# Mixture-of-experts tiles in two runs, the first from 24 of the 32 batches

### Which function is being tuned?

```python
x = x + xattn(layernorm(x), ctx)
xf = layernorm(x).reshape(-1, 128)
logits = xf @ router_w.T                       # (4096, 8)
top_vals, top_idx = jax.lax.top_k(logits, 2)
probs = softmax(top_vals)
for e in range(8):
    w = sum(where(top_idx == e, probs, 0))
    h = gelu(xf @ w1[e].T + b1[e], approximate=False)   # 512 wide
    out = out + w[:, None] * (h @ w2[e].T + b2[e])
x = x + out
```

### What was edited?

The tiles come in two runs. The first run is 40 full tiles of the rows of rounds 0 to 5 (24 batches); their table is worked out by VectorE in the last three slots of the attention loop. The tile stage starts on them when the rows of rounds 3 to 5 have landed. The steps of rounds 6 to 8, and the second table (31 tiles of what rows are left, those of the 24 batches first), are put between the tiles 0 to 31 on each engine. SyncE stores all eight pads at tile 32. The table is read eight entries per load instruction instead of one. The ratio of rounds 6 to 8 is taken on GpSimd as a power of e, in place of ScalarE's Exp. ScalarE issues the loads of the results of the first six groups of four batches during tiles 58 to 69, VectorE adds five of those groups between tiles, and only the others are left behind the last tile.

```diff
-TABLE = TILES + 5
+FIRST_ROUNDS = 6
+FIRST_BATCHES = ROUNDS[FIRST_ROUNDS]
+FIRST = FIRST_BATCHES * SEQ * TOPK // P - EXPERTS
+REST = TILES - FIRST
+OLD_TILES = FIRST + EXPERTS + 7
+FIRST_GROUPS = FIRST_BATCHES // GB
+FOUND_AT = OLD_TILES + 3
...
+        def table_values(engine, row, t, high):
+
+            return nc.values_load_multi_w_load_instructions(row[0:1, t:min(t + BULK, FIRST if t < FIRST else TILES)], engines=(engine,),
+                                                            min_val=0, max_val=high,
+                                                            skip_runtime_bounds_check_because="counts of at most TOKENS rows bound it")[1]
...
 
-            sp.wait_ge(table_steps, PADS_STEP)
-            for e in range(0, EXPERTS, 2):
-                at = sp.value_load(last_row_i[0:1, e:e + 1], min_val=0, max_val=EXPERTS * REGION - P)
-                sp.dma_start(dispatch_d[bass.ds(at, P), :], pad_row[:]).then_inc(pads_sent, 16)
-            sp.wait_ge(table_steps, TABLE_STEPS)
-
-            def load_tile(t, r, reuse):
-                if reuse:
+            def load_tile(t, r, at):
+                if t >= TRING:
                     sp.wait_ge(y_sent[r], ring_count(t - TRING, r))
-                at = sp.value_load(start_of[0:1, t:t + 1], min_val=0, max_val=EXPERTS * REGION)
                 sp.dma_start(xg[r], dispatch_d[bass.ds(at, P), :]).then_inc(xg_loaded[r], 16)
 
-            def load_w1(t, r):
+            def load_w1(t, r, e):
 
                 if t >= WRING:
                     sp.wait_ge(up_done, t - WRING + 1)
-                e = sp.value_load(expert_of[0:1, t:t + 1], min_val=0, max_val=EXPERTS - 1)
                 sp.dma_start(w1_ring[r][:], w1_t.rearrange("p e f -> p (e f)")[:, bass.ds(e * FF, FF)]).then_inc(w1_loaded[r], 16)
 
+            def store_pads():
+                sp.wait_ge(table_steps, PADS_STEP)
+                for e in range(EXPERTS):
+                    at = sp.value_load(last_row_i[0:1, e:e + 1], min_val=0, max_val=EXPERTS * REGION - P)
+                    sp.dma_start(dispatch_d[bass.ds(at, P), :], pad_row[:]).then_inc(pads_sent, 16)
+
+            sp.wait_ge(table_steps, FIRST_STEPS)
+            experts = table_values(mybir.EngineType.SP, expert_of, 0, EXPERTS - 1)
+            starts = table_values(mybir.EngineType.SP, start_of, 0, EXPERTS * REGION)
             for t in range(AHEAD):
-                load_w1(t, t)
-            for r in range(ROUND - RR, ROUND):
+                load_w1(t, t, experts[t])
+            sp.wait_ge(sexp_done, UNITS * BATCH)
+            for r in range(FIRST_ROUNDS - RR, FIRST_ROUNDS):
                 rows_gone(sp, r)
-            sp.wait_ge(pads_sent, 16 * EXPERTS)
-            sp.wait_ge(idle_rows_stored, 16)
-            for t in range(AHEAD):
-                load_tile(t, t, False)
-            for t in range(AHEAD, TILES):
-                load_w1(t, t % WRING)
-                load_tile(t, t % TRING, t >= TRING)
+            for t in range(TILES):
+                if t == FIRST - BULK:
+                    store_pads()
+                if t == FIRST:
+                    sp.wait_ge(table_steps, TABLE_STEPS)
+                    for r in range(ROUND - RR, ROUND):
+                        rows_gone(sp, r)
+                    sp.wait_ge(pads_sent, 16 * EXPERTS)
+                    sp.wait_ge(idle_rows_stored, 16)
+                if t and bulk_at(t):
+                    experts = table_values(mybir.EngineType.SP, expert_of, t, EXPERTS - 1)
+                    starts = table_values(mybir.EngineType.SP, start_of, t, EXPERTS * REGION)
+                if t >= AHEAD:
+                    load_w1(t, t % WRING, experts[in_bulk(t)])
+                load_tile(t, t % TRING, starts[in_bulk(t)])
+
+            def store_out(g):
+                part = slice(GB * g, GB * (g + 1))
+                sp.wait_ge(found_added, 2 * (g + 1))
+                sp.dma_start(out[:, part, :], xs[:, part, :]).then_inc(out_stored, 16)
+
+            for g in range(FIRST_GROUPS - 1):
+                store_out(g)
             for r in range(TRING):
                 sp.wait_ge(y_sent[r], 16 * ((TILES - 1 - r) // TRING + 1))
-            found_d = result_d.rearrange("(k p b) d -> k p b d", k=TOPK, b=BATCH)
-            for g in range(GROUPS):
+            for g in range(FIRST_GROUPS, GROUPS):
                 part = slice(GB * g, GB * (g + 1))
                 for k in range(TOPK):
                     sp.dma_start(found[k][:, part, :], found_d[k, :, part, :]).then_inc(found_loaded[g], 16)
-            for g in range(GROUPS):
-                part = slice(GB * g, GB * (g + 1))
-                sp.wait_ge(found_added, 2 * (g + 1))
-                sp.dma_start(out[:, part, :], xs[:, part, :]).then_inc(out_stored, 16)
+            for g in range(FIRST_GROUPS - 1, GROUPS):
+                store_out(g)
             sp.wait_ge(out_stored, 16 * GROUPS)
...
-            send_all(8)
+            share_ratio(6)
+
+            def between(t):
+
+                if t == 2:
+                    row_scale(8)
+                    place_rows(8)
+                if 5 <= t < 13:
+                    send_next(6)
+                if t == 13:
+                    share_ratio(7)
+                if t == 16:
+                    share_ratio(8)
+                if 19 <= t < 25:
+                    send_next(7)
+                if 25 <= t < 27:
+                    send_next(8)
...
+            def load_found(t):
+
+                g, k = divmod(t - FOUND_AT, TOPK)
+                if k == 0 and g == 0:
+                    for r in range(TRING):
+                        act.wait_ge(y_sent[r], 16 * ((OLD_TILES - 1 - r) // TRING + 1))
+                part = slice(GB * g, GB * (g + 1))
+                act.dma_start(found[k][:, part, :], found_d[k, :, part, :]).then_inc(found_loaded[g], 16)
 
             copy_xg(0, 0)
             for t in range(TILES):
@@ -906,6 +972,15 @@
                 gelu(t, t % 2)
                 if t:
                     gate_y(t - 1, (t - 1) % 2, (t - 1) % TRING)
+                if t == 6:
+                    copy_rows(7)
+                    copy_normed(7)
+                if t == 7:
+                    copy_rows(8)
+                if t == 8:
+                    copy_normed(8)
+                if FOUND_AT <= t < FOUND_AT + TOPK * FIRST_GROUPS:
+                    load_found(t)
...
+                if s == LAST_SLOT - 2:
+                    pe.wait_ge(carried, FIRST_ROUNDS)
+                    routed(pe, FIRST_ROUNDS - 1, 18)
+                    nc.tensor.matmul(first_total_ps, ones_b[:], carry[:, FIRST_ROUNDS, :], start=True, stop=True).then_inc(total_done, 1)
...
+            def between(t):
+
+                if t == 1:
+                    routed(pe, 6, 1)
+                    rank(6)
+                if t == 5:
+                    routed(pe, 6, 18)
+                    turn_rows(7)
+                if t == 6:
+                    turn_rows(8)
+                if t == 7:
+                    project_router(7)
+                if t == 9:
+                    project_router(8)
+                if t == 13:
+                    routed(pe, 7, 1)
+                    rank(7)
+                if t == 17:
+                    routed(pe, 8, 1)
+                    rank(8)
+                if t == 20:
+                    pe.wait_ge(carried, ROUND)
+                    routed(pe, 8, 18)
+                    nc.tensor.matmul(total_ps, ones_b[:], carry[:, ROUND, :], start=True, stop=True).then_inc(total_done, 1)
+
+            pe.wait_ge(resid_done, BATCH)
+            pe.wait_ge(table_steps, FIRST_STEPS)
             pe.wait_ge(w2_loaded, 16 * EXPERTS)
             turn_tile(0, 0, 0, True)
-            before_e, e, next_e = None, expert_reg(0), expert_reg(1)
+            experts = table_values(mybir.EngineType.PE, expert_of, 0, EXPERTS - 1)
             for t in range(TILES):
                 up(t, t % 2)
                 if t + 1 < TILES:
                     turn_tile(t + 1, (t + 1) % 2, (t + 1) % TRING)
                 if t:
-                    down(t - 1, (t - 1) % 2, before_e)
-                before_e, e, next_e = e, next_e, (expert_reg(t + 2) if t + 2 < TILES else None)
-            down(TILES - 1, (TILES - 1) % 2, before_e)
+                    down(t - 1, (t - 1) % 2, experts[in_bulk(t - 1)])
...
+            def table_first(part):
+
+                whole = floor_ceil[:, :, 1]
+                if part == 0:
+                    dve.wait_ge(total_done, 1)
+                    link(nc.vector.tensor_copy(count, first_total_ps[0:1, :]))
+                    link(nc.vector.tensor_tensor(over.rearrange("p e k j -> p e (k j)"), spread(count, 2 * TOKENS // P),
+                                                 by_tile(tile_lim, EXPERTS), ALU.is_gt))
+                    link(nc.vector.tensor_reduce(floor_ceil, over, AX.X, ALU.add))
+                    link(nc.vector.tensor_copy(ends[0][:, 0:EXPERTS], whole))
```

(185 more changed lines are left out.)

175 lines of the change are left out of this document (81 added, 94 removed).

### What did one profiled run look like?

One profiled execution on the slowest core, in us unless ns is written; L12 is line 12 of the kernel. 1 busy time (PEld: TensorE's weight loads), 2 busy tenths in 40 slices (PEclk: granted clock), 3 DMA queues, 4 the chain that ended last, 5 costly groups with the idle time before them and its releaser, 6 DMA issues.

```text
span 477.0 us, 12407 instructions
## 1 busy us (share of the span) xinstructions
PE 347.9 (73%) x3715; PEld 274.8 (58%) x3715; DVE 267.2 (56%) x819; ACT 228.0 (48%) x536; POOL 236.6 (50%) x380
## 2 busy tenths in 40 slices
PE   2627889989888968785962007998999999889900
PEld 0214456666556655563742006998889888889800
DVE  7245788858886767584455642443444444434426
ACT  1312657848674845355441003655555555546500
POOL 7774452424275745456367720654545454445510
PEclk9999989979997988788575556999999999989955
DMA  4694525736362342011011224665555565556359
GB/s 128 153 229 148 141 79 167 145 85 168 91 180 82 110 113 61 25 50 44 25 34 40 73 78 137 185 180 167 169 169 181 169 170 169 165 165 172 106 179 349
DMA packets 57120, 63.01 MB, mean 132 GB/s; under 512 B 14109, under 2 KB 40116, under 8 KB 56896
## 3 DMA queue, kind: packets, MB, share of 16 engines
q1 hardware_dynamic: 51584, 53.22, 40.5%
q0 software_dynamic: 4320, 8.47, 5.2%
q10 hardware_dynamic: 1152, 0.53, 0.4%
HBM read 37.65 MB, written 11.88 MB: 104 GB/s over the span
## 4 chain that ended last, share of the span: by engine, by line
PE 46%; DVE 15%; SPq 15%; issue 10%; DMA 7%; ACT 3%; POOL 3%; another core or an unknown queue 1%; POOLq 0%; ACTq 0%; DVEq 0%
PE smax L1151 8%; PE sexp L1160 8%; PE smax L940 7%; PE tail L984 6%; DVE shift L1220 5%; DMA stacks<-dispatch_d 3%; SPq L488 3%; SPq L495 3%; SPq L496 3%; PE feed L931 3%; SPq L489 2%; PE feed L1019 2%; SPq L411 2%; POOL dispatch_d L645 2%; PE sexp L948 2%
## 5 line engine op out<-in xcount | busy, mean ns | idle before, releaser
L1220 DVE TENSOR_REDUCE shift<-smax 128x4 f32<-128x512 f32 x128 | 86.4, 683 | 50.7 <-PE smax L940 47.8
L786 ACT ACTIVATE probs<-sexp 128x512 f32<-128x512 f32 x128 | 73.8, 593 | 37.0 <-PE sexp L948 31.7
L715 POOL DMA_INDIRECT result_d<-y_out,stacks x71 | 70.5, 992 | 37.7 <-issue 35.8
L1582 DVE TENSOR_TENSOR probs<-smax,b_cols 128x512 f32<-128x512 f32 x71 | 49.1, 691 | 64.8 <-PE smax L1151 51.7
L1151 PE MATMUL smax<-probs,w_ring 128*128 128x128 f32 x568 | 81.4, 288 | 3.0 <-ACT probs L891 1.7
L645 POOL DMA_INDIRECT dispatch_d<-rows_out,row_i x64 | 62.7, 980 | 37.1 <-DVE shift L1220 13.7
L1160 PE MATMUL sexp<-w_sb,probs 128*128 x568 | 78.1, 281 | 0.7 <-ACT probs L895 0.7
L1151 PEld LDWEIGHTS smax<-probs,w_ring 128*128 128x128 f32 x568 | 71.3, 197 | 9.5 <-issue 7.4
L940 PE MATMUL smax<-stacks 64*128 64x128 bf16 x512 | 54.9, 239 | 23.4 <-DVE shift L1220 11.8
L1160 PEld LDWEIGHTS sexp<-w_sb,probs 128*128 128x128 f32 x568 | 70.3, 194 | 1.9 <-issue 0.9
L940 PEld LDWEIGHTS smax<-stacks 64*128 64x128 bf16 x512 | 32.2, 102 | 52.8 <-DVE shift L1220 25.3
(11 more groups left out here) (191 smaller groups left out, 519.8 us busy)
## 6 DMA issues: line engine op xcount, KB each, us to landing
w_ring<-w_t_dram SPq DMA_DIRECT2D x71, 256.0 KB
stacks<-kpart SPq DMA_DIRECT2D x48, 128.0 KB
stacks<-qpart SPq DMA_DIRECT2D x48, 128.0 KB
stacks<-dispatch_d SPq DMA_DIRECT2D x71, 65.0 KB
stacks<-result_d SPq DMA_DIRECT2D x16, 256.0 KB, 5.7
ctx<-ctx_t_dram SPq DMA_DIRECT2D x8, 256.0 KB, 3.0
w_sb<-w_t_dram SPq DMA_DIRECT2D x8, 256.0 KB
out_dram<-xs SPq DMA_DIRECT2D x8, 256.0 KB, 5.8
```

Of the source, the lines that this page charges most:

```text
L715: nc.gpsimd.indirect_dma_start(out=result_d, out_offset=bass.IndirectOffsetOnAxis(ap=xg[r][:, D + 1:D + 2].bitcast(U32), axis=0), in_=y_ou ...
L786: nc.scalar.activation(dst, sexp[hp][:], ACT.Exp).then_inc(exp_done, 1)
L1220: nc.vector.tensor_reduce(shift4[n % 2][:, hp, 0, 4 * m:4 * m + 4], smax[hp][:], AX.X, ALU.max, negate=True).then_inc(max_taken, 1)
L1582: nc.vector.tensor_tensor(biased[i].rearrange("p (c t) -> p c t", c=FC), up_ps[i].rearrange("p (c t) -> p c t", c=FC), bias, ALU.add).then ...
```

### What were the times without the change?

| what | value |
|---|---|
| time, median of 3 runs | 475.11 us (471.68 to 475.81) |
| the profiled execution's own time | 479.09 us |
| span of its profile | 477.0 us |
| mean granted TensorE clock, share of full speed | 0.87 |
| TensorE busy | 347.9 us, 73% |
| VectorE busy | 267.2 us, 56% |
| ScalarE busy | 228.0 us, 48% |
| GpSimd busy | 236.6 us, 50% |

### Did it help?

The edit saved 5.3% of the run time.

The changed kernel took 453.11 us, median of 10 runs (447.38 to 456.68), against 475.46 us (471.68 to 478.43, 10 runs). The ratio is 0.9474, 95% interval 0.9421 to 0.9528; it is taken over undisturbed runs alone and so is not the quotient of the two medians. The change made the kernel 22 us faster by the medians, 25 us by the ratio. I had forecast 440 us, so 35 us faster, with a range of 428 to 452: the median lies 1 us above it, the ratio's 450.5 us inside.

The account below looks back on a forecast made before the run. The prediction took TensorE, busy 46.31 of 50 us, to bound the tile stage. Its terms, -27 + 5 - 8 = -30, led from 475 to 445 us; hoped-for VectorE slack made it 440, range 428 to 452.

Parts of the forecast that it names:

- Start of the tiles: Idle gap of TensorE before the first tile: tiles start near 262 us instead of near 289, removing about 27 us.
- The tail: After the last tile: with four loads and three groups left, about 15 us instead of 23.4, 8 less.
- The tile stage: The 71 tiles, about 165 us: some 5 us longer, routing work adding about 6 (TensorE) and 5 (VectorE), fewer issues returning 6.
- The gain of cheaper register loads: Tile stage: fewer issue instructions on SyncE give back at most 7%, or 11 us; counted as 6.
- The last step from the sum to the forecast: From 445 to 440 us: half of the tile stage's added delays may hide in VectorE's slack, busy 21.18 of 50 us.
- The rival: Tiles 0 to 31: in-order engines held up over 1.2 us per tile, 38 us lost, 478 us; no separate chance given.

### Why was the prediction right in sign and too high in size?

**The measured outcome.** The kernel went from 475.46 to 453.11 us (ratio 0.9474, 0.9421 to 0.9528). In the profiles the tiles start 26.8 us earlier, the tail is 9.7 us shorter and tiles 32 to 69 run 10.6 us faster; 25.1 us of this are given back in tiles 0 to 31. The largest single cause of what is given back is that GpSimd now issues two indirect DMAs per tile, 1.3 us apart, and TensorE's semaphore updates then come up to 5 us late, so that every engine waits. Eight such sends added to tiles that had none cost 10.7 us; the same sends moved away from tiles 5 to 13 brought those from 25.9 to 18.7 us, all routing steps left in place. Against the 2.02 us of tiles 32 to 69, tiles 0 to 31 lose 33 us; sixteen sends at 0.9 to 1.3 us each make an estimated 14 to 21 of them. The rest are VectorE's waits for the ratio (2 to 5 us) and routing steps whose cost no run separates.

**Start of the tiles: right.** Forecast near 262 us, because only the last row of round 5, the tile's load and the register loads stand before it; measured 262.66. SyncE's two loads of eight entries lie in this, 0.75 and 1.73 us. That it came so near is luck: in the six other profiles of kernels that are the same up to there, the first tile started at 254.7 to 261.1 us.

**The tail: right, a little small.** Forecast 8 us less, with four loads in place of sixteen; measured 9.7 less. From the last tile's gating, where the forecast counted 23.4 us before and 15 after, it is 13.3.

**The tile stage: the mis-sized term, and the step that failed.** The forecast was 5 us longer in all: 6 us given back by fewer issue instructions, 11 us added by TensorE's routing matmuls and VectorE's steps. Measured was 14.5 longer (25.1 - 10.6); at 2.02 us a tile this is an estimated 18 given back and 33 added. The step that failed is that GpSimd's sends were taken as free. I put a price on TensorE's and VectorE's routing work alone. In tiles 5 to 13 it was small: with the sends moved away they took 18.7 us with their routing steps, 0.5 over nine times 2.02. In tiles 14 to 31, with the waits for the ratio and the second table, it was not measured apart.

In its tile stage the kernel before issued about one indirect DMA per tile, so nothing there showed what two would do. Its attention loop did, in a stretch that the forecast does not look at. GpSimd's timeline there, and in the second fence the chain of waits:

```profile
219.41 1.00 POOL L645 DMA_INDIRECT dispatch_d<-rows_out,row_i  x1 [0.16 <-issue]
...
221.98 0.96 POOL L645 DMA_INDIRECT dispatch_d<-rows_out,row_i  x1 [0.30 <-issue]
...
223.64 0.98 POOL L645 DMA_INDIRECT dispatch_d<-rows_out,row_i  x1 [0.15 <-issue]
```

```profile
220.75 3.85 another core or an unknown queue
```

Four sends lie 1.3 to 1.7 us apart, and TensorE's update for matmuls with a recorded end of 221.43 comes at 224.60, 3.2 us late, with ScalarE waiting for it.

**The gain of cheaper register loads: right in kind, wrong in what makes it, and much too small.** I took TensorE for the bound, busy 46.31 of 50 us, so that at most 7% or 11 us could come back, and expected 6 from fewer issue instructions; tiles 32 to 69 alone gained 10.6, which is 12%. The busy share misled: a matmul of this stage is recorded for 0.28 us and the next starts 0.11 us later, so short gaps count as busy. At the same granted clock of 1.00, the kernel before has 369 matmuls in 46.31 us busy (350 to 400 us), 0.126 us each, the changed one 300 in 33.76 (360 to 394 us), 0.113 each. What set the pace was SyncE. But eight entries per load are not the cause: with one entry per load the kernel took 452.72 us. It is the bounds check behind each value that the new form of load leaves out: with one checked entry per load it took 468.88 us, 16 us more, and SyncE needed 2.16 us to come round to the next tile, as against tiles of 1.90 us; in the kernel before it needed 2.22. So this quiet part of the edit carries most of the net gain: with the check put back, the whole change is worth 1.2% (ratio 0.9885, 0.9845 to 0.9926). What leaving out the check alone gives the kernel before was not run.

**The last step from the sum to the forecast: wrong.** The terms gave 445 us. I took 440 because VectorE had slack and half the added delays might hide in it. They did not hide: its slack is of no use while it waits for TensorE's late updates, and its own chain with the ratio still cost 2 to 5 us. The terms' own sum was 8 us too low, and this step made it 13.

**The rival** in which the routing steps hold up tiles 0 to 31 by more than 1.2 us each and eat up the gain came nearer than the small chance I gave it: the hold-up was 0.8 us a tile against the kernel before (25.1 / 32), and 1.0 against tiles of 2.02 us. The steps' order had a part: with the ratios of rounds 7 and 8 taken earlier on GpSimd, tiles 14 to 21 fell from 25.4 to 20.4 us in the profile, though the total (450.7 us, ratio 0.9404, 0.931 to 0.9497) does not settle it. What the other steps of the second table cost in tiles 22 to 31 was not tried.

**What stays open.** Why closely spaced indirect DMAs of GpSimd delay TensorE's updates is not shown; the runs only narrow it. Eight 1 us powers on GpSimd in place of the sends left their tiles clean, and the same number of rows stored by SyncE's queue left 36.4 us against 36.3, so neither a busy GpSimd nor that traffic does it. Spacing of about 1.9 us was clean, 1.3 to 1.4 us was not. Sends in every second tile still make pairs 1.3 us apart; the kernel took 453.3 us, but 4.9 of these are a wait for the last send, so what wider spacing is worth is open between 2 and 5 us. Where the threshold lies was not measured.

### What carries over to other kernels?

Before work is moved under a stage that another engine bounds, look at what kind of instruction it is and how close it comes to its like: one indirect DMA of GpSimd per tile was free, two in a row were not. Look for the same pattern in the other stages of the kernel before: here its attention loop had it. Where an engine that only issues DMAs sets the pace, list what stands between two issues; a bounds check on each loaded register can cost more than the number of loads. A high busy share of TensorE does not make it the bound; compare the time per matmul, or the pace of the engine that feeds it. When a sum of terms from rows is made, leave it: a further step of slack that no row shows is a guess.

### What did the runs show of the hardware that I had not expected?

- Indirect DMAs issued by GpSimd 1.3 to 1.4 us apart: TensorE's semaphore updates up to 6.4 us after the recorded ends of its matmuls (in the run with eight more sends), the last of a stretch about 1 us after GpSimd's pause (296.74 and 297.86 us), VectorE's within 0.03 us. The kernel before has it in its attention loop, 3.2 us at 224.60 us. A stall of that length came even from the kernel's own stores when a backlog was made up. The Trainium skill, Perfetto Trace Analysis, section DMA Instruction — SWDGE (GPSIMD), says that the recorded interval of such a DMA is the making of its descriptors, not the transfer; no run here shows more than that 0.96 to 1.03 us of it are recorded for each.
- A checked register load against an unchecked one: 0.27 us of load in both, and with the check 0.15 us of register work, an assert and the gaps between them behind it; over the kernel 16 us.
- A stall costs twice: the granted clock was 1.00 in 270 to 284 us, 0.89 in 310 to 360, where TensorE had waits of 3 to 4 us; after the 5.08 us wait in the run with powers eight up matmuls took 2.05 us, where they take 1.06. At the lower of its two levels, 1.2 GHz, the stage also started, at a granted 0.52 from 262 to 270 us, TensorE having had no instruction in 250 to 260.
